# Edge preparation and the first node stage of a graph network run as one stage

### Which function is being tuned?

```python
h = jnp.maximum(_layernorm(x, axis=-1), 0.0)
x = x + _L0_gnn_ref(h, L0_gnn_W, ..., edge_index, edge_type_3)
...
def _L0_gnn_ref(x, W, att_src, att_dst, bias, rel_w, edge_index, edge_type):
    ...
    for r in range(N_REL):
        h = (x @ W[r]).reshape(N, HEADS, HEAD_DIM)
        a_s = jnp.einsum('nhc,hc->nh', h, att_src[r])
        a_d = jnp.einsum('nhc,hc->nh', h, att_dst[r])
        score = jax.nn.leaky_relu(a_s[src] + a_d[dst], NEG_SLOPE)
        ...  # softmax over the edges of one destination and relation
        out = out + weights[r] * (rel_out + bias[r])
    return out
```

### Which lines change?

The separate first block is gone. Its parts become functions that the node stage calls when it is given start=True, so that each engine runs them in one block. On VectorE the order becomes: start_v (constants, the list for the first gather, statistics of x), the rest of the normalization, weight preparation, bounds_v, the seven quads, slots_v, and the copy for the node data. On TensorE: start_pe, quad 0, quad 1's transposes, bounds_pe, the rest, slots_pe. SyncE issues the weight loads right behind the first load, and the store of the slot rows (slots_sp) behind the table stores. GpSimd's order stays. The last part, offsets_v (one-partition arithmetic on the PSUM offsets, and the wait for the last four slot gathers), moves to the start of VectorE's work in l0_edges. Some tiles move to other memory so that both stages' data fit; the bounds product goes to PSUM bank 3 and the slot transposes to banks 4 to 6.

```diff
-        with nc.Block() as block:
...
+        def start_v(v, do):
...
+            do(v.scalar_tensor_tensor(sval0, bc(rel_p, [P, NB0]), float(-RB0), sval0, ALU.mult, ALU.add))
+            v.wait_ge(s_x, 32)
+            for t in range(NT):
+                ins = v.bn_stats(stats[:, t, :], x[:, t, :])
+            do(ins)
+
+        def bounds_v(v, do):
+            v.wait_ge(s_G, 16)
+            do(v.tensor_copy(Growf, Grow))
...
+        def slots_v(v, do):
+            v.wait_ge(s_R0, 16 * NB0)
+            do(v.tensor_copy(R0f[0:RW0], R0[0:RW0, :, 0:3, :]))
...
+            v.wait_ge(s_tr, 1)
+            do(v.tensor_copy(i0, ps[:, 4, 0:NS0]))
+            do(v.tensor_copy(codeT, ps[:, 5, 0:NS0]))
+            do(v.tensor_copy(rows1[0], ps[0:1, 6, 0:NS0]))
+
+        def offsets_v(v, do):
+            tnr, rel, off, stp = rows1
+            do(v.tensor_scalar(tnI0, tnr, float(LW0), None, ALU.mult))
...
+            do(v.tensor_copy(offI0, off))
+            v.wait_ge(s_R3, 16 * NB)
...
                 @block.sync
                 def _(sp):
+                    if start:
+                        start_sp(sp)
                     if prep_sp:
                         prep_sp(sp, s_wd)
+                    if start:
+                        edges_sp(sp)
                     if table_sp:
...
+                    if start:
+                        slots_sp(sp)
...
                 @block.vector
                 def _(v):
                     do = Chain(v, s_c)
+                    if start:
+                        start_v(v, do)
                     if norm:
-                        norm_stats_v(v, do, s_var, s_std, have=have)
+                        norm_stats_v(v, do, s_var, s_std, have=start)
...
                     if prep_v:
                         prep_v(v, do, s_wd, s_pw, s_pwc)
                     v.nop().then_inc(s_w, 1)
+                    if start:
+                        bounds_v(v, do)
                     for q, tiles in enumerate(QUADS):
...
                     evacuate(v, "v", len(QUADS) - 1)
+                    if start:
+                        slots_v(v, do)
                     if after_v:
...
                         if q == 0:
                             pe.wait_ge(s_w, 1)
+                        if start and q == 1:
+                            bounds_pe(pe)
                         if q:
                             pe.wait_ge(s_htc, q)
                             products(q - 1)
                     pe.wait_ge(s_htc, len(QUADS))
                     products(len(QUADS) - 1)
+                    if start:
+                        slots_pe(pe)
...
+                    offsets_v(v, do)
                     first_slots()
```

More of the change, by code:

```diff
@@ L202, in build @@
         te0, te = A1[:, 4136:4136 + NB0], A1[:, 4152:4152 + NB]
[L203 to L207, removed]
+        te0_i, te_i = SMI[:, 224:224 + NB0], SMI[:, 208:208 + NB]
+        rows1 = [A3[0:1, NS0 * k:NS0 * (k + 1)] for k in range(4)]
+        base1 = A3[0:1, 2000:2000 + NS0 // G]
+        CODE = A4[:, 2328:2328 + NB0 * P].rearrange("p (b e) -> p b e", b=NB0)
+        CODEB = A4[:, 3864:3864 + NB0 * P // 2].bitcast(BF16).rearrange("p (b e) -> p b e", b=NB0)
         R0f = A3[:, 0:NB0 * 384].rearrange("p (b q e) -> p b q e", b=NB0, q=3)
@@ L214, in build @@
         stats = SM[:, 0:NT * 6].rearrange("p (t w) -> p t w", t=NT)
[L216 removed]
+        s_pad, s_tab, s_dst = sem("s_pad"), sem("s_tab"), sem("s_dst")
         s_io, s_id, s_lc, s_ps, s_pj, s_G, s_te, s_R0, s_R3, s_row, s_tr, s_dd, s_x = (
             sem(f"s_{n}") for n in ("io", "id", "lc", "ps", "pj", "G", "te", "R0", "R3", "row", "tr", "dd", "x"))
[L220 to L394 removed]
@@ new lines, in start_sp, with edges_sp @@
+        def start_sp(sp):
+            sp.dma_start(dst_i[0:EP, :], dst_in.rearrange("(p e) -> p e", p=EP)).then_inc(s_dst, 16)
+        def edges_sp(sp):
+            for q, arr in enumerate((dst_in, src_in, t3_in, t5_in)):
+                sp.dma_start(edge_tab[0:ET - 1, q * P:(q + 1) * P],
+                             arr[0:(ET - 1) * P].rearrange("(t e) -> t e", e=P)).then_inc(s_tab, 16)
+                sp.dma_start(edge_tab[ET - 1:ET, q * P:q * P + EREST],
+                             arr[(ET - 1) * P:E].rearrange("(a e) -> a e", a=1)).then_inc(s_tab, 16)
+            sp.wait_ge(s_pad, 2)
+            for q in range(4):
+                sp.dma_start(edge_tab[ET - 1:ET, q * P + EREST:(q + 1) * P],
+                             pad_i[0:1, (48 if q else 0):(48 if q else 0) + P - EREST]).then_inc(s_tab, 16)
@@ new lines, in slots_sp, with start_act, start_pool @@
+        def slots_sp(sp):
+            sp.wait_ge(s_row, 1)
+            sp.dma_start(dl0_dram.rearrange("(b p e) -> p b e", b=NB0, e=P), CODEB[0:RB0]).then_inc(s_dd, 16)
+            sp.wait_ge(s_dd, 16)
+        def start_act(a):
+            a.dma_start(x[:, 0:FULL, :], x_in[0:FULL * P, :].rearrange("(t p) d -> p t d", p=P)).then_inc(s_x, 16)
+            a.wait_ge(s_pad, 3)
+            a.dma_start(x[0:REST, FULL, :], x_in[FULL * P:N, :]).then_inc(s_x, 16)
+            a.wait_ge(s_x, 32)
+        def start_pool(g):
+            g.memset(ident[:, :], 0.0).then_inc(s_io, 1)
+            g.iota(iota_row[:, :], [[1, P]], base=0, channel_multiplier=0,
+                   allow_small_or_imprecise_dtypes=True).then_inc(s_io, 1)
+            g.iota(iota_p[:, :], [[0, 1]], base=0, channel_multiplier=1,
+                   allow_small_or_imprecise_dtypes=True).then_inc(s_io, 1)
+            g.wait_ge(s_io, 3)
+            g.affine_select(out=ident[:, :], in_=ident[:, :], compare_op=ALU.not_equal, fill=1.0,
+                            base=0, pattern=[[-1, P]], channel_multiplier=1).then_inc(s_id, 1)
+            g.iota(sval0, [[RB0, NB0]], base=0, channel_multiplier=1,
+                   allow_small_or_imprecise_dtypes=True).then_inc(s_io, 1)
+            g.iota(sval, [[RB, NB]], base=0, channel_multiplier=1,
+                   allow_small_or_imprecise_dtypes=True).then_inc(s_io, 1)
+            g.iota(iota_ns, [[1, NS]], base=0, channel_multiplier=0,
+                   allow_small_or_imprecise_dtypes=True).then_inc(s_io, 1)
+            g.wait_ge(s_pj, 1)
+            g.indirect_dma_start(out=Grow, out_offset=None, in_=dst_in.rearrange("(p e) -> p e", e=EC),
+                                 in_offset=bass.IndirectOffsetOnAxis(ap=pj_i, axis=0)).then_inc(s_G, 16)
+            g.wait_ge(s_tab, 16 * 12)
+            g.wait_ge(s_te, 1)
+            for b in range(NB0):
+                g.indirect_dma_start(out=R0[0:RW0, b].rearrange("p q e -> p (q e)"), out_offset=None, in_=edge_tab[:, :],
+                                     in_offset=bass.IndirectOffsetOnAxis(ap=te0_i[0:RW0, b:b + 1], axis=0)
+                                     ).then_inc(s_R0, 16)
+            g.wait_ge(s_te, 2)
+            for b in range(NB):
+                g.indirect_dma_start(out=R3[0:RB, b].rearrange("p q e -> p (q e)"), out_offset=None, in_=edge_tab[:, :],
+                                     in_offset=bass.IndirectOffsetOnAxis(ap=te_i[0:RB, b:b + 1], axis=0)
+                                     ).then_inc(s_R3, 16)
+            g.wait_ge(s_R3, 16 * NB)
@@ new lines, in start_pe, with bounds_pe, slots_pe @@
+        def start_pe(pe):
+            pe.wait_ge(s_lc, 1)
+            pe.matmul(ps[:, 7, 0:EP], ones[0:EP, :], diagA[0:EP, 0:EP], start=True, stop=True).then_inc(s_ps, 1)
+        def bounds_pe(pe):
+            pe.wait_ge(s_lc, 2)
+            pe.matmul(ps[:, 3, 0:P], ones[:, :], diagA, start=True, stop=True).then_inc(s_ps, 1)
+        def slots_pe(pe):
+            pe.wait_ge(s_row, 1)
+            for q, Q in enumerate((I0f, CODE)):
+                for b in range(NB0):
+                    pe.transpose(ps[:, 4 + q, b * RB0:(b + 1) * RB0], Q[0:RB0, b, :], ident[0:RB0, 0:RB0])
+            for b in range(NB0):
+                last = pe.transpose(ps[0:1, 6, b * RB0:(b + 1) * RB0], tnc0[0:RB0, b:b + 1], ident[0:RB0, 0:RB0])
+            last.then_inc(s_tr, 1)
@@ new lines, in start_v @@
+        def start_v(v, do):
+            do(v.memset(ones[:, :], 1.0))
+            v.memset(pad_i[:, 0:48], 8192).then_inc(s_pad, 1)
+            v.memset(pad_i[:, 48:96], 0).then_inc(s_pad, 1)
+            v.memset(x[:, FULL, :], 0.0).then_inc(s_pad, 1)
+            v.memset(zeros[:, :], 0.0)
+            do(v.memset(FV, 0.0))
+            v.wait_ge(s_io, 3)
+            do(v.tensor_scalar(thr, iota_p[:, :], float(TB), float(TB), ALU.mult, ALU.add))
+            do(v.tensor_scalar(thd, iota_p[:, :], float(P - TB), float(-95 * P - TB), ALU.mult, ALU.add))
+            do(v.tensor_scalar(thm, iota_p[:, :], 96.0, None, ALU.is_ge))
+            do(v.tensor_tensor(thd, thd, thm, ALU.mult))
+            do(v.tensor_tensor(thr, thr, thd, ALU.add))
+            do(v.tensor_scalar(rel_p, iota_p[:, :], float(RB0), None, ALU.is_ge))
+            do(v.scalar_tensor_tensor(rel_p, iota_p[:, :], float(2 * RB0), rel_p, ALU.is_ge, ALU.add))
```

(100 more changed lines are left out.)

68 lines of the change are left out of this document (removed).

### What did one profiled run look like?

The page is one execution under the profiler, slowest core; times in us unless marked ns, Lnnn a source line. Parts: engine busy times, 40 slices in busy tenths (PEclk is TensorE's granted clock), DMA queues, the critical chain, the costliest instruction groups (busy, mean ns, idle before and its releaser), DMA issues. The chain is left out here.

```text
span 3346.9 us, 36087 instructions
## 1 busy us (share of the span) xinstructions
PE 1751.0 (52%) x9674; PEld 1456.9 (44%) x9674; DVE 1829.9 (55%) x4829; ACT 1570.4 (47%) x3049; POOL 2101.4 (63%) x2157
## 2 busy tenths in 40 slices
PE   1265575565566666623333335355766553556554
PEld 1154565564344444423333334344655433445543
DVE  5767688868487777721111115255555642555546
ACT  1155565561399888610000002355766513657655
POOL 2576777760177777747777752777777037777760
PEclk9656776777788888866565567677778766778777
DMA  3532333322422222211111133444444044444430
GB/s 88 109 86 70 77 85 75 79 72 59 119 54 53 53 54 53 54 50 53 53 52 53 53 42 103 130 125 125 129 125 123 5 120 131 124 125 132 124 109 20
DMA packets 176188, 279.84 MB, mean 84 GB/s; under 512 B 52270, under 2 KB 105767, under 8 KB 176001
## 3 DMA queue, kind: packets, MB, share of 16 engines
q0 software_dynamic: 82784, 199.15, 22.7%
q1 hardware_dynamic: 92379, 76.79, 8.5%
q10 hardware_dynamic: 838, 1.60, 0.2%
HBM read 253.00 MB, written 25.19 MB: 83 GB/s over the span
## 5 line engine op out<-in xcount | busy, mean ns | idle before, releaser
L1553 POOL DMA_INDIRECT A<-tab,i x832 | 818.3, 983 | 447.4 <-issue 253.0
L1345 POOL DMA_INDIRECT A<-tab,A x832 | 791.4, 951 | 458.3 <-issue 253.1
L1378 PE MATMUL ps<-A 128*128 128x128 f32 x1664 | 346.7, 393 | 519.3 <-DMA A<-tab,A 514.8
L721 POOL DMA_INDIRECT A<-tab,A x465 | 470.4, 1012 | 216.0 <-issue 140.3
L1378 PEld LDWEIGHTS ps<-A 128*128 128x128 f32 x1664 | 320.5, 296 | 554.5 <-issue 554.4
L1686 DVE TENSOR_TENSOR A<-A,ps 128x1024 f32<-128x1024 f32 x104 | 127.0, 1221 | 511.6 <-DMA A<-tab,i 499.9
L1641 PE MATMUL ps<-A 128*128 128x132 f32 x1664 | 300.4, 353 | 123.3 <-ACT A L1590 100.8
L1623 PE MATMUL ps<-A 128*128 x1664 | 281.6, 340 | 154.8 <-ACT A L1573 154.3
L1641 PEld LDWEIGHTS ps<-A 128*128 128x128 f32 x1664 | 277.4, 256 | 165.5 <-issue 165.1
L1623 PEld LDWEIGHTS ps<-A 128*128 128x128 f32 x1664 | 270.2, 254 | 166.0 <-issue 163.7
L1400 DVE TENSOR_SCALAR A<-iota_row,A 128x128 f32<-128x128 f32 x416 | 88.3, 300 | 434.4 <-PE ps L1378 421.6
(11 more groups left out here) (421 smaller groups left out, 3341.0 us busy)
## 6 DMA issues: line engine op xcount, KB each, us to landing
A<-dl_dram SPq DMA_DIRECT2D x104, 256.0 KB
A<-tab,A POOLq DMA_INDIRECT x1297, 2.5
hid<-dl_dram SPq DMA_DIRECT2D x59, 256.0 KB, 3.4
A<-tab,i POOLq DMA_INDIRECT x832, 2.8
tab<-A SPq DMA_DIRECT2D x5, 768.0 KB, 8.4
A<-tab SPq DMA_DIRECT2D x9, 384.0 KB, 6.3
tab<-A SPq DMA_DIRECT2D x2, 1536.0 KB, 5.9
tab<-A SPq DMA_DIRECT2D x5, 512.0 KB, 7.1
```

The source lines that it names most:

```text
L721: g.indirect_dma_start(out=ring_b[n % NR0][:, k, 0:WA0], out_offset=None, in_=tab0, in_offset=bass.IndirectOffsetOnAxis(ap=i0[:, s:s + 1], ...
L1345: g.indirect_dma_start(out=rows_b[n % 4][:, k, :], out_offset=None, in_=table, in_offset=bass.IndirectOffsetOnAxis(ap=idx[:, s:s + 1], axis=0)
L1378: last = pe.matmul(psf[:, ds(tiles[k], P)], oh_b[n % 2][:, k * P:(k + 1) * P], rows_b[n % 4][:, k, :], start=False, stop=False, skip_group ...
L1553: g.indirect_dma_start(out=rows_b[n % NROW][:, k, :], out_offset=None, in_=tab3, in_offset=bass.IndirectOffsetOnAxis(ap=i3[:, s:s + 1], ax ...
```

### How fast was the old version?

| | before |
|---|---|
| median of 3 executions | 3352.82 us (3346.06 to 3353.59) |
| profiled execution, its own time | 3348.73 us |
| its span | 3346.9 us |
| mean granted clock of TensorE, share of full speed | 0.726 |
| busy: TensorE matmul / VectorE / ScalarE / GpSimd | 52% / 55% / 47% / 63% |
| first block | starts with the span, VectorE's last instruction ends at 66.0 us |
| node stage | VectorE's first instruction at 66.56 us, its last ends at 98.8 us |
| edge stage | VectorE's first instruction at 110.24 us, GpSimd's first gather at 110.87 us |

### What did the forecast say?

Up to the first edge stage VectorE was taken as the engine everything waits for: 32.5 us of idles - 5 for x + 0.5 for one stage boundary, about 28 us. 3352.8 - 28 = 3325 us, range 3313 to 3337 us.

### What happened to the run time?

New time over old: 0.9935, so faster.

| | before | after |
|---|---|---|
| median of 4 executions each | 3352.05 us (3346.06 to 3353.59) | 3330.07 us (3327.2 to 3335.45) |
| after / before | | 0.9935, 95% interval 0.9921 to 0.995 |
| profiled execution, its own time / its span | 3348.73 / 3346.9 us | 3327.2 / 3325.4 us |
| mean granted clock of TensorE | 0.726 | 0.721 |
| VectorE's edge-stage preparation (first slots) begins | 110.24 us | 91.21 us |

The kernel is faster by 22 us (interval 17 to 26 us). The page of the changed kernel: span; busy time, share and instructions of each engine; VectorE's busy tenths in 40 slices; and the edge stage's gathers, with GpSimd's busy time, the mean ns of one, and the idle time before them.

The account below looks back on a forecast made before the run.

Parts of the forecast that it names:

- VectorE idles 32.5 us in four places and the change fills them: Up to the first edge stage: VectorE idles of 6.13, 11.01, 3.93 and 11.42 us get filled, gaining 32.5 us.
- x has landed at 13 us, so 5 us come back: At the start: statistics, reached at about 8 us, now wait for x, taking 5 us off the gain.
- The slot gathers start at about 36 us and are in at 54 us, before the quads end near 61 us: Before the edge stage: gathers start some 8 us later, yet VectorE should not have to wait for them.
- The offset arithmetic stays on VectorE's path, merely behind the first gather: At the edge stage's start: about 5 us of VectorE work stays on its path, only later in order.
- GpSimd waits for free buffers in its ring, so its gathers move by VectorE's gain and not by more: Edge stage: ring-slot waits of 7.76 and 8.06 us let gathers move by 28 us, not 33 us.
- It would end slower if TensorE's clock fell to half for the products and stayed there, while contention on the DMA engines kept the slot gathers back: Through the edge stage's first chunks: gain eaten, kernel ends at some 3365 us; chance of slower 0.02.
- Everything later is unchanged: Later stages: no further gain or loss, so the end is 3352.8 - 28 = 3325 us.

### Why was the prediction right, and where its sum was off?

The prediction was that the kernel gets faster by 28 us, to 3325 us; it took 3330 us, 22 us faster (interval 17 to 26 us). **The main cause is the one named: VectorE no longer idles while the slot gathers and the table stores land.** In the trace these two idles were 11.0 and 11.4 us before and are 0 and 3.7 us after, which is 18.7 of the 19.0 us by which VectorE's edge-stage preparation ("first slots") begins earlier. With a wait for the gathers put in front of the quads (the transposes and products of the tiles, four at a time) and one for the stores in front of the slot work, and all else of the change kept, the gain was gone entirely: 3355.9 us, 1.0024 times the kernel before as timed beside it, and first slots began at 116.5 us instead of 91.2 us (110.2 us before the change). Either wait alone moved them by about 14 us.

Point by point:

- *VectorE idles 32.5 us in four places and the change fills them.* Three were filled fully: boundary rows 6.1 us, slot gathers 11.0 us, weights 3.9 us. Of the fourth, 11.4 us at the block's end, 3.7 us stayed. This term was counted in full and mis-sized. The slot rows' store is issued in SyncE's order behind the wait for the table stores, at 83.7 us, though its data were ready at about 76 us. Issued by ScalarE at 76.9 us it cut the wait to 1.9 us. So the store's place cost 1.85 us. Of the rest some 0.55 us stays at any block's end, which the sum left out, and 1.3 us fit the tables being stored later than VectorE's work lasts; why they are later is open.
- *x has landed at 13 us, so 5 us come back.* It landed at 15.8 us and cost 7.7 us, 2.7 us more than allowed: the second of the mis-sized terms after the former, and an estimate with no row under it. The weight loads were moved beside x's transfer by the same change, and the DMA engines were full (share 0.99 from 5 to 10 us, 0.87 from 10 to 15 us). With the weights and the copies that make up the edge table held back until x was in, it came at 11.7 us.
- *Not in the sum at all:* the square root's table load on ScalarE, 1.28 us, used to run at the head of its block beside VectorE's first instructions (wait 0.35 us) and now stands between statistics and normalization (wait 1.69 us); 0.56 us of a gap in front of the weight preparation; and VectorE waits for products 8.5 us in all instead of 7.3 us, the difference lying at the first ones.
- The sum with the measured sizes: 28 - 2.7 (x) - 3.7 (block's end) - 1.3 (table) - 0.6 (gap) - 0.8 (products, net of 0.4 us less for the transposes) = 18.9 us. First slots begin 19.0 us earlier.
- *The slot gathers start at about 36 us and are in at 54 us, before the quads end near 61 us.* The order of events held, the times were early: they are issued from 42.4 us and the quads end at 67.1 us, and nobody waits. Where VectorE was made to wait for them they were in at 60.2 and 61.4 us, so the margin is 6 to 7 us, as predicted.
- *The offset arithmetic stays on VectorE's path, merely behind the first gather.* Right, and since VectorE idles 3.7 us at the block's end it costs there what it would not have cost before: with it put back in front of the block's end, first slots came 3.2 us sooner, counted from the start of the slot work.
- *GpSimd waits for free buffers in its ring, so its gathers move by VectorE's gain and not by more.* Right. Its first gather of the edge stage starts 23.9 us earlier, its first wait grew from 7.8 to 11.3 us, and from there on it is 19.1 us ahead.
- *It would end slower if TensorE's clock fell to half for the products and stayed there, while contention on the DMA engines kept the slot gathers back.* Neither came about. The granted clock read 1.00 from 44 to 67 us, over all the products, and the gathers were in time. In the edge stage's first 50 us it read 0.50, as it nearly did before (0.53).
- *Everything later is unchanged.* In code yes. The two profiled executions differ by 21.5 us, 19.0 us of it before first slots; the edge stage was 2.4 us longer (673.1 and 675.5 us), layer 1 and after 4.9 us shorter (2496.6 and 2491.6 us). In the eight traces of this study, whose code is the same there, the first of these ranges from 671.0 to 685.7 us and the second from 2489.6 to 2497.1 us, the kernel before not standing apart. So about 19 us are explained by traced causes, and the other 3 us of the medians' 22 are within what executions differ by. Two later sets of 13 executions of the kernel before had medians of 3349.6 and 3348.6 us; against these the changed kernel's 3330.1 us, not timed beside them, is 19 to 20 us less. That the total missed by only 5 us, where the stretch that the sum is about missed by 9, is luck of the executions.

### What carries over to other kernels?

Add up the idles of the engine that everything waits for, then list for each place where work is moved to what that work itself needs there: here the moved statistics needed x, the moved square root its table, and together with the wait left at the block's end they took back 7.7 of the expected 28 us. When loads are moved to the front, the one that is needed first must not share the DMA engines with those that are needed late. An overlap that starts another engine earlier (the first gathers beside the offset arithmetic) brought nothing here, since that engine waits for a buffer later on, and it cost 3.2 us before first slots, since the engine that it was taken from stood idle at the old place.

### What did the runs show of the hardware?

- The square root's ACTIVATE starts at 23.58 us, 0.01 us after its table load (22.29 us, 1.28 us long) ends. The Trainium skill ("ScalarE: Activation LUTs", section "What ACT_TABLE_LOAD costs") gives about 1283 ns for the load, with which this trace agrees, and about 1380 ns more for a drain at every switch to another set of functions, which does not show here; the engine had been idle for 21.5 us before it, and whether a busy one would show it these runs don't say.
- The first products take longer than the later ones: TensorE had done nothing for 14.2 us, and the first eight records (45.12 us on) take 5.15 us, the later groups of eight 2.91 us. In the kernel before, after 4.15 us of nothing and one quad's transposes, the first eight took 4.39 us and the later ones 2.91 us as well. The granted clock reads 1.00 over these stretches, so the profile doesn't explain it; why they are slow stays open.
- With the same code and much the same instructions, the edge stage alone differs by up to 14.7 us between executions (671.0 to 685.7 us). In the longest one the clock granted from 100 to 200 us into the stage was 0.64, in the kernel before 0.69, and the third wait of GpSimd for a ring slot was 6.9 us in it and absent there. A change of 3 us is better read from a stretch of the trace than from a whole execution of this kernel.
